# Earlier routing of three batches, and a new division of the final mixing among VectorE, GpSimd and TensorE

## What was changed

The last batch's choice moves from step 2 of the expert pipeline to step 1, its rank and its positions to step 2; the router of the middle tiles moves from step 1 to step 3. In the attention the gate product and the rank of the second batch come earlier on TensorE, the statistics of the third batch move from the end of its own pass to the pass after it, and the first batch's positions end ahead of the maximum over partitions. At the end GpSimd mixes the third batch, VectorE mixes the last batch's pairs before the sums are there (in place of the third batch), and the products with the identity are gone. The last five tiles are weighted on VectorE, with gb multiplied in, instead of on ScalarE; so the sums only have to be added to x.

```diff
 # GpSimd, behind its last scatter and one-hot matrix
+            pool.wait_ge(gb_loaded, 16)
+            pool.wait_ge(y_loaded[B - 2], 16)
+            pair = ysb[:, (B - 2) * J * K2:(B - 1) * J * K2].rearrange("p (j k) d -> p j k d", k=K2)
+            to, mine = mixed[:, B - 2], x[:, B - 2]
+            nc.gpsimd.tensor_tensor(to, pair[:, :, 0], pair[:, :, 1], ALU.add).then_inc(third_step, 1)
+            pool.wait_ge(third_step, 1)
+            nc.gpsimd.tensor_tensor(to, to, gb[:, B - 2].unsqueeze(1).to_broadcast([P, J, P]), ALU.mult) \
+                .then_inc(third_step, 1)
+            pool.wait_ge(third_step, 2)
+            nc.gpsimd.tensor_tensor(mine, to, mine, ALU.add).then_inc(third_mixed, 1)
...
 # ScalarE
-            guess2(2)
             gap_exp(1)
             h2_take(1)
+            guess2(2)
...
             def weight(t):
+                if t >= SENT:
+                    return
...
 # VectorE, attention
                 if b == 3:
-                    positions_begin(1)
-                    positions_end(1)
+                    def positions1():
+                        positions_begin(1)
+                        positions_end(1)
+
+                    dve.wait_ge(x1_ready, 3)
+                    variances(1, range(2 * J, 3 * J), var2_ready, positions1)
...
                 if b == 2:
                     positions_begin(0)
+                    positions_end(0)
...
-                if b < B - 1:
+                if b < 2:
                     dve.wait_ge(x1_ready, b + 1)
                     variances(1, range(b * J, b * J + J), var2_ready)
...
 # VectorE, expert steps
             for i in range(NT + 4):
-                if i == 3:
-                    positions_begin(B - 1)
                 if has(i) and i >= 1:
                     first_sum(i)
                 if i == 1:
-                    middle_tiles_end()
+                    choice(B - 1)
                 if i == 2:
-                    choice(B - 1)
-                if i == 3:
-                    positions_end(B - 1)
+                    positions_begin(B - 1)
...
+                if i == 2:
+                    positions_end(B - 1)
                 if has(i + 2):
                     xt_rest(i + 2)
+                if i == 3:
+                    middle_tiles_end()
...
                     vec.tensor_tensor(y1[:, t % 2], psum[:, y_in(t), 0:P], b3, ALU.add).then_inc(m_y1, 1)
+                    if t >= SENT:
+                        dve.wait_ge(scattered[t % YR], 16 * (t // YR))
+                        dve.wait_ge(m_y1, t + 1)
+                        vec.scalar_tensor_tensor(out=y[:, t % YR], in0=y1[:, t % 2],
+                                                 scalar=xg[:, t % XR, AT_P:AT_P + 1], in1=gb[:, B - 1],
+                                                 op0=ALU.mult, op1=ALU.mult).then_inc(direct_ready, 1)
...
                     for n in range(3):
-                        mix_step(2, n, 0, J)
+                        mix_step(B - 1, n, 0, J)
...
             for h in range(2):
...
-                vec.tensor_tensor(to, psum[:, SUM[h], 0:HALF * P].rearrange("p (j d) -> p j d", j=HALF),
-                                  gb[:, B - 1].unsqueeze(1).to_broadcast([P, HALF, P]), ALU.mult) \
-                    .then_inc(gated_ready, 1)
-                dve.wait_ge(gated_ready, h + 1)
-                vec.tensor_tensor(mine, to, mine, ALU.add).then_inc(out_ready, 1)
+                vec.tensor_tensor(mine, psum[:, SUM[h], 0:HALF * P].rearrange("p (j d) -> p j d", j=HALF),
+                                  mine, ALU.add).then_inc(out_ready, 1)
...
 # TensorE, scores of the batches, then the expert steps
+                    if i == 0 and b == 3:
+                        gate(1)
...
+                    if i == 0 and b == 2:
+                        gate(0)
                     if i == 0 and b >= 2:
-                        gate(b - 2)
                         turn_h2(b - 2)
-                    if i == 2 and b == 3:
+                    if i == 1 and b == 3:
                         rank(1)
...
                 if has(i) and i >= 1:
                     up(i)
+                if i == 2:
+                    rank(B - 1)
...
-                if i == 2:
-                    rank(B - 1)
...
                     down(NT - 1)
-                    sum_pairs()
                     sum_rows(SENT + 3)
                     sum_rows(SENT + 4)
```

More of the change, by code:

```diff
@@ L306, in adaln_block @@
         y_loaded = [sem(f"y_loaded{n}") for n in range(B + 1)]
+        third_step = sem("third_step")
+        third_mixed = sem("third_mixed")
+        direct_ready = sem("direct_ready")
         out_ready = sem("out_ready")
@@ L313, in adaln_block @@
         sum_ready = sem("sum_ready")
-        gated_ready = sem("gated_ready")
         rec_all = rec[:, :, :].rearrange("p e n -> p (e n)")
@@ L455, in _ @@
                 sp.dma_start(out_v[:, b], x[:, b]).then_inc(out_stored, 16)
-            sp.wait_ge(out_ready, B)
+            sp.wait_ge(out_ready, B - 1)
             sp.dma_start(out_v[:, B - 1, 0:HALF], x[:, B - 1, 0:HALF]).then_inc(out_stored, 16)
@@ L834, in _ @@
             bias_g(NT - 1)
-            weight(NT - 4)
             st_take(NT - 2)
-            weight(NT - 3)
             silu(NT - 1)
             st_take(NT - 1)
-            weight(NT - 2)
-            weight(NT - 1)
-            act.wait_ge(out_ready, B - 1)
+            act.wait_ge(third_mixed, 1)
             nc.scalar.dma_start(out_v[:, B - 2], x[:, B - 2]).then_inc(out_stored, 16)
-            act.wait_ge(out_ready, B + 1)
+            act.wait_ge(out_ready, B)
             nc.scalar.dma_start(out_v[:, B - 1, HALF:], x[:, B - 1, HALF:]).then_inc(out_stored, 16)
@@ L860, in over_j, with variances @@
                 return t[:, b].unsqueeze(1).to_broadcast([P, J, P])
-            def variances(layer, blocks, done_sem):
+            def variances(layer, blocks, done_sem, between=None):
                 for n in blocks:
@@ L865, in variances @@
                 done(ins)
+                if between:
+                    between()
                 for n in blocks:
@@ L1124, in _ @@
                     refine2_end(0)
-                if b == 2:
-                    positions_end(0)
                 dve.wait_ge(gmx_bc_ready, b + 1)
@@ L1207, in mix_step @@
                     dve.wait_ge(y_loaded[b], 16)
+                    if b == B - 1:
+                        dve.wait_ge(y_loaded[B], 16)
                     done(vec.tensor_tensor(to, pair[:, :, 0], pair[:, :, 1], ALU.add))
@@ L1213, in mix_step @@
                     ins = vec.tensor_tensor(mine, to, mine, ALU.add)
-                    if last == J:
+                    if last == J and b < B - 1:
                         ins.then_inc(out_ready, 1)
+                    if b == B - 1:
+                        done(ins)
             parts = [(b, n, h) for b in range(2) for n in range(3) for h in range(2)]
@@ L1257, in _ @@
                     dve.wait_ge(m_y_ps, t + 1)
-                    if t >= 2:
+                    if 2 <= t < SENT + 2:
                         dve.wait_ge(m_y, t - 1)
+                    if t >= SENT + 2:
+                        dve.wait_ge(direct_ready, t - 1 - SENT)
                     vec.tensor_tensor(y1[:, t % 2], psum[:, y_in(t), 0:P], b3, ALU.add).then_inc(m_y1, 1)
+                    if t >= SENT:
[4 more added lines that the diff above has]
+                                                 op0=ALU.mult, op1=ALU.mult).then_inc(direct_ready, 1)
                 if i in TABLE_AT:
@@ L1280, in _ @@
                     for n in range(3):
-                        mix_step(2, n, 0, J)
+                        mix_step(B - 1, n, 0, J)
             for h in range(2):
                 half = slice(h * HALF, h * HALF + HALF)
-                to, mine = mixed[:, B - 1, half], x[:, B - 1, half]
+                mine = x[:, B - 1, half]
                 dve.wait_ge(sum_ready, h + 1)
-                vec.tensor_tensor(to, psum[:, SUM[h], 0:HALF * P].rearrange("p (j d) -> p j d", j=HALF),
-                                  gb[:, B - 1].unsqueeze(1).to_broadcast([P, HALF, P]), ALU.mult) \
-                    .then_inc(gated_ready, 1)
-                dve.wait_ge(gated_ready, h + 1)
-                vec.tensor_tensor(mine, to, mine, ALU.add).then_inc(out_ready, 1)
+                vec.tensor_tensor(mine, psum[:, SUM[h], 0:HALF * P].rearrange("p (j d) -> p j d", j=HALF),
+                                  mine, ALU.add).then_inc(out_ready, 1)
         @block.tensor
@@ L1550, in sum_rows @@
                            stop=False, skip_group_check=True)
-                pe.wait_ge(m_y, t + 1)
+                pe.wait_ge(direct_ready, k + 1)
                 pe.wait_ge(one_hot_ready, k + 1)
@@ L1558, in sum_rows @@
                         ins.then_inc(sum_ready, 1)
[L1560 to L1567, removed]
             for i in range(NT + 3):
```

## What the kernel has to compute

```python
h = layernorm(x) * (1 + ca) + sa
x = x + ga * attention(h)          # max and sum over the whole 512x512 matrix of a batch
h = layernorm(x) * (1 + cb) + sb
logits = h @ gate_w + gate_b;  topv, topi = top_k(logits, 2);  probs = softmax(topv)
for e in range(8):
    we = sum(probs * (topi == e))
    z = (h @ w1[e] + b1[e]) * (h @ w2[e] + b2[e])
    y = silu(z @ wg[e] + bg[e]) @ w3[e] + b3[e]
    out = out + we * y
x = x + gb * out
```

## The kernel as it stood

| | |
|---|---|
| time, median of 3 runs | 184.42 us (184.0 to 186.22) |
| profiled execution, its own time | 183.09 us |
| its span | 181.4 us |
| TensorE busy | 166.2 us (92%) |
| VectorE busy | 132.2 us (73%) |
| ScalarE busy | 123.9 us (68%) |
| GpSimd busy | 112.1 us (62%) |
| TensorE busy in 66 to 81 us | 12.17 of 15.0 us |
| TensorE busy in 81 to 99 us | 16.71 of 18.0 us |
| TensorE busy in 99 to 166 us | 67.0 of 67.0 us |
| TensorE busy in 166 to 181.4 us | 11.52 of 15.4 us |
| granted TensorE clock, mean | 0.996 |
| GpSimd's wait for the last batch's row numbers | 4.7 us, to 78.97 us |

### Its profile

The page is one execution under the profiler, slowest core; times in us unless marked ns, Lnnn a source line. Parts: engine busy times, 40 slices in busy tenths (PEclk is TensorE's granted clock), DMA queues, the critical chain, the costliest instruction groups (busy, mean ns, idle before and its releaser), DMA issues.

```text
span 181.4 us, 4699 instructions
## 1 busy us (share of the span) xinstructions
PE 166.2 (92%) x1114; PEld 134.2 (74%) x1114; DVE 132.2 (73%) x485; ACT 123.9 (68%) x323; POOL 112.1 (62%) x160
## 2 busy tenths in 40 slices
PE   2999899999979798698998999999999999999992
PEld 1537575776837546477886998999999999998991
DVE  1776645675586757887986887787887878898773
ACT  6147778978337554766776887887888888878520
POOL 7266899996777667347874444455554444998400
PEclk9999999999999999999999999999999999999998
DMA  4996975999111124324313222112111224514353
GB/s 144 230 273 205 263 259 162 360 381 327 59 59 46 59 73 98 84 73 120 91 43 90 62 62 61 59 58 60 43 54 48 58 59 133 158 33 141 90 149 113
DMA packets 31264, 22.40 MB, mean 124 GB/s; under 512 B 3074, under 2 KB 30093, under 8 KB 31238
## 3 DMA queue, kind: packets, MB, share of 16 engines
q1 hardware_dynamic: 28326, 17.57, 33.6%
q0 software_dynamic: 2112, 4.14, 6.8%
q10 hardware_dynamic: 800, 0.39, 0.7%
HBM read 15.78 MB, written 6.53 MB: 123 GB/s over the span
## 4 chain that ended last, share of the span: by engine, by line
PE 76%; DVE 9%; POOL 4%; issue 4%; ACT 4%; DMA 1%; DVEq 0%; SPq 0%; POOLq 0%
PE psum L1539 9%; PE psum L1599 5%; PE psum L1404 5%; PE psum L1589 5%; PE psum L1601 5%; PE psum L1600 5%; PE psum L1299 5%; PE psum L1580 4%; PE psum L1300 4%; PE psum L1301 4%; PE psum L1339 4%; PE psum L1373 3%; PE psum L1310 3%; PE psum L1455 2%; PE psum L1555 2%
## 5 line engine op out<-in xcount | busy, mean ns | idle before, releaser
L604 POOL DMA_INDIRECT y_rows<-y,xg x34 | 38.8, 1142 | 32.7 <-ACT y L795 30.9
L574 POOL DMA_INDIRECT xs_rows<-rows,pos_i x32 | 31.0, 968 | 16.3 <-issue 8.5
L1063 DVE TENSOR_TENSOR ex<-psum,rec 128x512 f32<-128x512 f32 x39 | 27.0, 691 | 12.4 <-PE psum L1301 11.4
L1599 PE MATMUL psum<-rec,zt_hi 128*128 x78 | 25.5, 327 | 0.4 <-issue 0.4
L1539 PE MATMUL psum<-rec,st 128*128 x156 | 23.6, 275 | 0.0
L517 POOL TENSOR_TENSOR rec<-raw,rec 128x256 fp32r<-128x256 f32 x32 | 22.0, 724 | 2.4 <-ACT rec L683 2.4
L1600 PE MATMUL psum<-rec,zt_lo 128*128 x78 | 22.0, 282 | 0.0
L1601 PE MATMUL psum<-rec,zt_hi 128*128 x78 | 22.0, 282 | 0.0
L807 ACT ACTIVATE ht<-psum 128x256 f32<-128x256 f32 x39 | 15.0, 384 | 9.2 <-PE psum L1601 8.6
L1539 PEld LDWEIGHTS psum<-rec,st 128*128 128x128 f32 x156 | 20.6, 191 | 0.0
L1299 PE MATMUL psum<-rec,xt 128*128 x39 | 18.6, 476 | 1.2 <-DVE ex L1063 1.1
(11 more groups left out here) (237 smaller groups left out, 392.7 us busy)
## 6 DMA issues: line engine op xcount, KB each, us to landing
xg<-xs_rows SPq DMA_DIRECT2D x39, 65.0 KB, 1.9
raw<-in_L_ffn_w_dram SPq DMA_DIRECT2D x8, 256.0 KB, 4.7
raw<-in_L_ffn_wg_dram SPq DMA_DIRECT2D x4, 512.0 KB
rec<-in_L_ffn_b_dram SPq DMA_DIRECT2D x2, 1024.0 KB, 7.1
raw<-y_rows SPq DMA_DIRECT2D x3, 512.0 KB, 4.3
x<-in_L_attn_x_dram SPq DMA_DIRECT2D x4, 256.0 KB, 4.6
rec<-in_L_ffn_w_dram SPq DMA_DIRECT2D x2, 512.0 KB, 6.0
rec<-in_L_ffn_bg_dram SPq DMA_DIRECT2D x1, 1024.0 KB, 10.4
```

The lines of the kernel that those rows point to most:

```text
L574: nc.gpsimd.indirect_dma_start(xs_rows, bass.IndirectOffsetOnAxis(pos_i[:, n:n + 1].bitcast(U32), axis=0), rows[:, b % 2, j, k], None).the ...
L604: nc.gpsimd.indirect_dma_start(y_rows, bass.IndirectOffsetOnAxis(xg[:, t % XR, AT_TO:AT_TO + 1].bitcast(U32), axis=0), y[:, t % YR], None, ...
L1063: vec.tensor_tensor(x12[:], psum[:, UP], b12, ALU.add).then_inc(m_x12, 1)
L1599: mm(acc, hi, w_hi, start=False, stop=False, skip_group_check=True)
```

## Forecast, written ahead of the run

TensorE was taken as full in the steady expert loop, with gains only at the start, where VectorE's queue sets the pace, and the end. -1.0 (end) - 0.4 (start) + 0.2 (statistics) = -1.2 us: 183.2 us, range 181.4 to 184.8.

## Timing with the edit

Change in run time: +1.5%.

The changed kernel took 187.27 us (median of 6 runs, 186.39 to 188.58), the kernel before 184.55 (184.0 to 186.22) beside it: ratio 1.015, 95% interval 1.009 to 1.021. It is 1.5% slower. The profiled execution took 186.55 us with a span of 184.7 us, where the kernel before had 181.4.

What follows compares the result with a forecast made beforehand.

Steps and rivals of the forecast that it cites:

- GpSimd's three passes fit beside that: At the end, GpSimd's three passes over the third batch fit beside the other work, with no time added.
- The weighting on VectorE: At the end, VectorE weights five tiles, about 0.3 us each, three or four of them where it has no pause.
- The last sums end about where they do now: At the end, the last sums end near 177.4 us, although 1.73 us of TensorE's pair products go.
- The saving at the end: Behind the last sums, fewer operations let the final store be issued 0.8 to 1.2 us sooner, taken as 1.0.
- The start: Start of the expert tiles: 0.4 us gained net of the router's return, perhaps 0.2 lost ahead of it.
- the fourth maximum: In the attention, the third batch's statistics ahead of the maximum of the fourth scores cost perhaps 0.2 us.
- the router, back at tile 3: In the expert tiles, the router's return at tile 3 takes again about half of some 0.7 us gained.
- The forecast's slow case: At the end, the last batch's rows land late, the maximum starts 0.5 us later too: 185.3 us.

Runs made afterwards that it cites:

- the early part: The kernel before with only the early hunks (attention's order; last batch's choice, rank, positions; router at tile 3), its end untouched: 182.33 us, ratio 0.996.

## Review

### Why the prediction was wrong

The forecast was 183.2 us, 1.2 less than before the change; measured were 187.27, 1.5% more than before. The main cause: GpSimd's three two-input passes over the third batch hold up VectorE, which sits on the chain that ends the kernel. In the changed kernel a weighting took 1.83 us instead of 0.35 and a pair of additions 2.79 instead of 0.76 while these passes ran; each ended 0.16 to 0.28 us behind a pass. With the passes left out the same instructions took 0.35 and 0.76 us, the tail (from VectorE's first sum of the last tile to the end of the span) fell by 3.57 us, and the kernel took 183.23 us, 0.998 of the kernel before, where the whole change took 1.015.

- **"GpSimd's three passes fit beside that": the step that failed.** The forecast put them at nothing. GpSimd did have the time: the passes were done at 172.71 us, 12 us before the end of the span. What they do to the engine beside them was left out. All of VectorE's held instructions have two inputs in SBUF. Its bias sums read one of theirs from PSUM, and none of those ran beside a two-input pass; but in the kernel before, VectorE's 128x512 addition of the attention's result to x, with one input in PSUM, took 0.75 us in all four batches, in two of them beside two-input passes of GpSimd. The Trainium skill (SBUF — State Buffer, SBUF: two separate sides) states that of a VectorE instruction with two SBUF inputs and a GpSimd instruction that reads SBUF, the one that starts first has the port pair that they share for the whole instruction, and the other waits. For GpSimd's two-input passes the trace agrees (1.83 us against 0.35), and a product of VectorE that began together with the second pass was not held (0.41 us). For one-input passes it agrees in part: with them in the same place VectorE lost 1.2 us and not 3.5, and an instruction that began 0.60 us behind the start of such a pass took its usual 0.35 us. The kernel before did give a warning: a product of VectorE that began 0.19 us behind the start of a one-input pass of GpSimd took 0.79 us instead of 0.43. It lay off the chain that ended last, which ran over TensorE there.

- **The weighting on VectorE: right in kind, too small.** It was put at 0.3 us a tile, three or four tiles without a pause; that makes 0.9 to 1.2 us, but the forecast let the mixing begin only 0.6 later. The four that stand ahead of the last bias sum delayed it by 1.26 us: without GpSimd's passes it began 11.64 us behind the last tile's first sum, and 10.38 with the weighting back on ScalarE.

- **"The last sums end about where they do now": failed.** The pair products were 1.73 us of TensorE on the chain, and also what kept TensorE at work while VectorE mixed. In the changed kernel it waited 2.92 us ahead of the last sum, the granted clock fell to 0.50 (1.2 GHz), and the last sum took 2.08 us, against 1.16 in the runs where the clock stayed at 1.00. Filling the waits with products into an unused bank kept the clock at 1.00 and shortened the tail by 0.86 us in the trace; it still left 19.92 us, so the clock is a consequence and not the main cause. Nor is it lost by the missing products alone: with them gone, the weighting back on ScalarE and no passes on GpSimd, TensorE waited 1.25 us and the clock stayed at 1.00.

- **The saving at the end: not there in the forecast's own division of the work.** A gain of 1.0 us was forecast, with the weighting on VectorE counted in and GpSimd's passes at nothing. With just these passes left out the tail was 17.21 us, 1.14 longer than before. It was 15.07, 1.0 shorter, only with the weighting back on ScalarE too; that this is also 1.0 is luck. Nor does the 183.23 us without the passes bear the forecast out: the start gave more than was forecast, the end gave nothing, and the kernel before took 183.94 beside it, not 184.42.

- **The start: right sign, too small.** A gain of 0.2 us was forecast. In the profiled execution the tile loop was 1.41 us ahead at its last tile, but 0.43 of that stands already at VectorE's maximum of the third batch's scores (39.08 against 39.51), which stands ahead of every edit. Counted from that maximum, the fourth maximum came 0.10 us later, about as forecast, and VectorE's product of tile 1 began 0.8 us sooner (0.5 was forecast): 33.70 to 33.73 us behind the third maximum in the six traces with the early part, 34.51 and 34.52 in the two without it. That the router, back at tile 3, takes 0.4 again does not show. From tile 1's product to the last tile five of the six took 90.98 to 91.26 us and one 92.41, the two without it 91.31 and 92.16; this scatter is larger than the term, so it stays open. The early part alone took 0.996 of the kernel before.

The tail in steps, from traces: 16.07 us before, 1.0 less for the last batch mixed without pair products (and the third not mixed at all), 2.14 more for the weighting on VectorE (1.26 of its queue, 0.88 behind it, where the last sum ran at half clock), 3.57 more for GpSimd's passes: 20.78 us. Each step is the difference of two runs' tails, so that they add up is no check of them.

- **The forecast's slow case named another mechanism**, the last batch's rows landing late, and it did not happen: in the changed kernel the last mixing follows the addition before it without a pause (176.84 us), and what comes behind it is late because what stood ahead of it was.

### What to carry to other kernels

Before work is moved to an idle engine, look at what runs beside it then: VectorE's two-input instructions in SBUF were stretched until the end of GpSimd's two-input passes, so 4.2 us of passes that are off the chain put 3.6 us on it. Price such a pass by the length of the passes that VectorE will meet, not by GpSimd's free time. Work taken from TensorE while it waits for VectorE is not a saving in full: here 1.73 us of products went, and a wait of 2.92 us (2.56 without GpSimd's passes) and a last sum at half clock came in their place. Of the kernels run here that do the whole work, only the one with the early part alone was faster than the kernel before (0.996).

### What the hardware showed that was not expected

- A two-input GpSimd pass of 128x512 f32 (1.28 to 1.55 us) held VectorE's instructions with two SBUF inputs to its end, but for one that began together with it. A one-input pass (1.5 to 1.8 us) held those that began in its first 0.2 us, and one begun before its recorded start, until 0.78 to 0.99 us behind its start; those that began 0.60 us or later behind it and met no further pass ran at their usual pace, but for one at 0.49 us instead of 0.42.
- An addition of VectorE with one input in PSUM took 0.75 us with a two-input GpSimd pass beside it and without one.
- The fall of TensorE's clock was not decided by the length of the last wait alone: after 2.92 us of waiting the last sum ran at 0.50 in the changed kernel, and after 2.56 us too without GpSimd's passes, but at 1.00 after 2.92 us in the run with one-input passes. There TensorE had waited 0.62 us, not 2.09 and 0.54, in the stretch before. The row of that run, for its last sum:

```profile
179.30:180.60 1.30, 1.16 (x8) 0.97 (x8) 0.48 (x2) 0.00 (x0) 0.00 (x0) 1.00 0.00 0
```

Why it held there, and not in the run without the passes, which had waited no more than 0.3 us ahead of the 2.56, stays open.
